# Gathers by 16 and 32 examples from joined tables, and x, its layouts and x_bd as rings of quarters

## The chip, the cores and the metric

The kernel runs on one core of a Trainium2 chip. The time is the device time of one launch in microseconds (us), and the median of several runs is quoted. Lower is better.

## What is computed

1,024 examples each look up one row of 16 floats in each of 39 tables. The 39 x 16 embeddings go through three layers of a compressed interaction network (CIN) with 128 outputs each, and the sums over the 16 columns go with 16 dense numbers through a small network of two hidden layers.

```python
e = jnp.stack([tbl_0[ids[:, 0]], ..., tbl_38[ids[:, 38]]], axis=1)      # (1024, 39, 16)
def _cin_layer(X0, Xi, W, b):                                           # Wr = W.reshape(H, 39, Fi)
    return jnp.einsum('hjk,bjd,bkd->bhd', Wr, X0, Xi) + b[None, :, None]
for W, b in Ws:                                                         # three layers, 128 outputs each
    Xi = _cin_layer(X0, Xi, W, b)
    res.append(Xi.sum(axis=2))
h = jnp.concatenate([z, dense_ctx], axis=1)                             # (1024, 400)
h = jnp.maximum(h @ W_top1 + b_top1, 0.0)
h = jnp.maximum(h @ W_top2 + b_top2, 0.0)
y = h @ W_top3
```

## The kernel before

The batch is cut into 8 tiles of 128 examples, a tile into 16 groups of 8 examples. A group holds 8 examples x 16 columns = 128 rows of work. Two groups are a pair, four groups (32 examples) a quarter. All waits and the order on each engine are written out by hand: every engine has its own program, and semaphores join them.

**x.** POOL (GpSimd) gathers the rows of one table for 128 examples with one indirect DMA (`gather`, L368), so a tile takes 39 of them. The first tile goes to `emb_first`; PE transposes it (`x_stage_one`, L715) and ACT writes it to `x_f` (`x_f_copy`, L418), 60 rows: the 39 fields and 21 of them again. Later tiles go to `emb`, SP writes the whole tile to DRAM (`turned`, L315) and reads it back turned into `x_f` (L324). Their gathers stand between POOL's additions, by the tables NOW_FIRST, NEXT_FIRST, NOW and NEXT (gathers per group).

**Layouts.** `x_lay` holds, for one quarter, six arrangements of 3 x 39 rows, each rotated, in two alternating buffers. SP fills a quarter with 18 DMAs out of `x_f` (`lay_out`, L299). For the first quarter PE makes them instead with matmuls against `spread` (`first_fill`, L732) and ACT and DVE copy them out (`first_copy`, L251). DVE multiplies them to `z` (`products`, L593), four groups ahead of the group in work, and z has room for two pairs.

**The loop** (`body` of each engine). PE makes the first layer of the next pair (`layer0`, L744, into bank `cin0`); ACT and DVE turn it into `x1_hi` and `x1_lo` (L426, L614). For the second layer PE multiplies with `w1_hi` and `w1_lo` in ten chunks of a group, three matmuls each (L753): five go to ACT, which scales them by `x_bd` (L445) for POOL to add (L381), and five to DVE, which multiplies and adds (L631) one group later. ORDER sets their places, c = 0 to 9. DVE sums to `x2` (L639), and PE multiplies that with `x_diag` (`g_matmul`, L777, two groups later, at c = 4). The third layer and the top network of a tile (L787 to L816) stand in groups 2 to 5 of the next one. `x_bd` is made by PE transposes out of `x_f` (`x_stage_two`, L723) and a copy of ACT (L464), half a tile at a time, at groups 11 and 6 (X_BD_PLACES), and SP copies it by quarters to `x_diag` with 8 DMAs (`load_diagonal`, L307).

**The order ahead of the loop.** SP loads all constants and weights in turn, w1 with L278, w2 and the top weights behind it (L279 to L287). ACT casts w1 to `w1_hi` (L544), DVE makes `w1_lo` in 20 pieces between the gathers (L679). PE runs 28 matmuls on the identity, four after each of the last seven gathers (L898). Then come the first tile's transposes, fills, copies, products and first layer, and only then the loop.

## Time and profile before

| | us |
|---|---|
| median of 3 runs (1360.95 to 1361.44) | 1361.07 |
| the profiled execution | 1360.69 |
| its span, first to last instruction | 1358.9 |
| PE busy (95% of the span) | 1295.6 |
| DVE busy (81%) | 1106.2 |
| POOL busy (78%) | 1063.7 |
| ACT busy (63%) | 856.9 |

The profiled execution took 1.8 us more than its span, and lies 0.4 us below the median. PE's granted clock over the span is 0.994 of full speed. Times in the trace are from the first instruction on. Matmuls overlap in the record, so a line's mean duration is longer than the distance from one matmul to the next; where a distance is meant, it is taken from start times.

### The profile page before, as it was taken

The page shows a single profiled execution, that of the slowest core. Times are in us where ns is not written, and L with a number is a line of the kernel's source. Part 1 is how long each engine was busy: PE and PEld are TensorE (multiplying, and loading weights), DVE is VectorE, ACT ScalarE, POOL GpSimd, SP SyncE. Part 2 cuts the span into 40 slices and gives each one's busy share as a digit, 9 for nine tenths or more (in the row PEclk, how much of TensorE's full clock was granted, in tenths as well). Part 3 has the DMA queues.
Part 4 walks back from the last instruction along what each step waited for, and adds up shares of the span by engine and source line. Part 5 has one row for each costly group of instructions (what it writes and reads, how often), then busy time and mean ns, then how long its engine had stood idle before and what let it go on. Part 6 is the DMA issues. An engine that isn't in the chain of part 4 may idle for free.

```text
span 1358.9 us, 22647 instructions
## 1 busy us (share of the span) xinstructions
PE 1295.6 (95%) x6256; PEld 1072.1 (79%) x6256; DVE 1106.2 (81%) x2849; ACT 856.9 (63%) x2855; POOL 1063.7 (78%) x850
## 2 busy tenths in 40 slices
PE   0699999999999999999999999999999999999998
PEld 0577877888888788888888888887888888888887
DVE  2269999689986999779996899968997799968984
ACT  1156766466765777567775677657675667756773
POOL 7779899679986799778996789867997789845662
PEclk9889999999999999999999999999999999999999
DMA  6121231022111221113210221112211132101000
GB/s 231 33 68 49 37 82 47 17 45 64 48 48 45 32 58 41 42 45 64 56 44 18 47 65 48 48 44 33 55 41 46 46 63 56 42 16 39 6 1 1
DMA packets 100327, 64.90 MB, mean 48 GB/s; under 512 B 70821, under 2 KB 77069, under 8 KB 99525
## 3 DMA queue, kind: packets, MB, share of 16 engines
q1 hardware_dynamic: 89513, 60.70, 16.8%
q0 software_dynamic: 10688, 2.76, 2.7%
q8 instruction: 50, 0.82, 0.3%
q14 instruction: 76, 0.62, 0.2%
HBM read 14.02 MB, written 2.24 MB: 12 GB/s over the span
## 4 chain that ended last, share of the span: by engine, by line
PE 81%; POOL 9%; DVE 5%; issue 4%; ACT 1%; DMA 0%; POOLq 0%; DVEq 0%; ACTq 0%
PE y_act L753 27%; PE y_dve L753 26%; PE cin L744 13%; PE misc L787 5%; POOL parts L381 5%; PE g_ps L777 4%; DVE parts L631 4%; POOL emb_first L368 3%; POOL emb L368 2%; PE misc L798 1%; PE misc L808 1%; PE misc L723 1%; PE misc L800 0%; PE y_dve L732 0%; DVE z L593 0%
## 5 line engine op out<-in xcount | busy, mean ns | idle before, releaser
L445 ACT ACTIVATE scaled<-y_act,x_bd 128x128 f32<-128x128 f32 x2560 | 725.7, 374 | 407.3 <-PE y_act L753 392.5
L631 DVE SCALAR_TENSOR_TENSOR parts<-y_dve,x_bd,parts 128x128 f32<-128x128 f32 x2432 | 665.7, 339 | 175.2 <-PE y_dve L753 155.2
L381 POOL TENSOR_TENSOR parts<-parts,scaled 128x512 f32<-128x512 f32 x384 | 576.5, 1501 | 113.5 <-ACT scaled L445 93.0
L368 POOL DMA_INDIRECT emb<-in_tbl,ids_tile x295 | 284.2, 963 | 51.7 <-POOL parts L381 25.2
L753 PE MATMUL y_act<-w_hi,x_hi 128*128 128x512 f32 x640 | 320.7, 501 | 1.8 <-DVE x_lo L614 1.2
L753 PE MATMUL y_dve<-w_hi,x_hi 128*128 128x512 f32 (+1 forms) x640 | 287.7, 450 | 9.4 <-DVE parts L631 8.6
L744 PE MATMUL cin<-z,w 117*128 117x256 f32 (+1 forms) x896 | 268.3, 382 | 0.0
L753 PE MATMUL y_act<-w_hi,x_lo 128*128 128x512 f32 x640 | 251.9, 394 | 0.0
L753 PE MATMUL y_act<-w_lo,x_hi 128*128 128x512 f32 x640 | 250.5, 391 | 0.0
L753 PE MATMUL y_dve<-w_hi,x_lo 128*128 128x512 f32 (+1 forms) x640 | 244.4, 382 | 0.0
L753 PE MATMUL y_dve<-w_lo,x_hi 128*128 128x512 f32 (+1 forms) x640 | 243.7, 381 | 0.0
L593 DVE TENSOR_TENSOR z<-x_lay 117x1024 f32<-117x1024 f32 x128 | 240.3, 1879 | 1.7 <-ACT x_lay L251 1.6
L381 POOL TENSOR_TENSOR parts<-scaled 128x512 f32<-128x512 f32 x128 | 165.4, 1292 | 91.2 <-ACT scaled L445 53.3
L744 PEld LDWEIGHTS cin<-z,w 117*128 117x128 f32 (+1 forms) x896 | 170.5, 191 | 33.5
L639 DVE TENSOR_REDUCE x<-parts 128x128 f32<-128x640 f32 x128 | 167.2, 1306 | 4.4
L753 PEld LDWEIGHTS y_dve<-w_hi,x_hi 128*128 128x128 f32 x640 | 120.3, 188 | 48.9 <-DVE parts L631 28.4
L753 PEld LDWEIGHTS y_act<-w_hi,x_hi 128*128 128x128 f32 x640 | 120.2, 188 | 31.9 <-ACT scaled L445 5.5
L753 PEld LDWEIGHTS y_act<-w_hi,x_lo 128*128 128x128 f32 x640 | 120.1, 188 | 27.0
L753 PEld LDWEIGHTS y_act<-w_lo,x_hi 128*128 128x128 f32 x640 | 121.0, 189 | 23.1
L753 PEld LDWEIGHTS y_dve<-w_lo,x_hi 128*128 128x128 f32 x640 | 120.9, 189 | 20.8
L753 PEld LDWEIGHTS y_dve<-w_hi,x_lo 128*128 128x128 f32 x640 | 120.1, 188 | 21.4
L434 ACT COPY g_sb<-g_ps 128x320 f32<-128x320 f32 x128 | 96.7, 756 | 8.9 <-PE g_ps L777 8.9
(90 smaller groups left out, 650.5 us busy)
## 6 DMA issues: line engine op xcount, KB each, us to landing
x_lay<-x_f SPq DMA_DIRECT2D x558, 78.0 KB
emb<-in_tbl,ids_tile POOLq DMA_INDIRECT x295
x_diag<-x_bd SPq DMA_DIRECT2D x256, 9.8 KB
g_sb<-in_w_t SPq DMA_DIRECT2D x1, 2496.0 KB, 13.1
w<-in_w_t SPq DMA_DIRECT2D x1, 2496.0 KB, 19.3
turned<-emb SPq DMA_DIRECT2D x7, 312.0 KB, 5.2
x_f<-turned SPq DMA_DIRECT2D x7, 312.0 KB
x_f<-turned SPq DMA_DIRECT2D x7, 128.0 KB
```

The source lines that it names most:

```text
L368: nc.gpsimd.indirect_dma_start(out=to[:, f * D:(f + 1) * D], out_offset=None, in_=tables[f], in_offset=bass.IndirectOffsetOnAxis(ap=indice ...
L381: nc.gpsimd.tensor_tensor(out_, a, b, ALU.add).then_inc(s_pool, 1)
L434: nc.scalar.copy(g_sb[:, :, GB * i:GB * i + GB].rearrange("k j b -> k b j"), g_ps[:, 0:GB * FJ].rearrange("k (b j) -> k b j", b=GB)).then_ ...
L445: ins = nc.scalar.activation(to[:, k * H:(k + 1) * H], y_act[(AC * i + m) % ACT_BANKS][:, k * H:(k + 1) * H], ACT.Copy, scale=x_bd[:, i, j ...
L593: nc.vector.tensor_tensor(to.rearrange("r (m n) c -> r m n c", m=NA), lay[:, 0:NA, :].unsqueeze(2).broadcast_to([KR, NA, NB, P]), lay[:, N ...
L631: nc.vector.scalar_tensor_tensor(out=acc, in0=bank[:, k * H:(k + 1) * H], scalar=x_bd[:, i, j:j + 1], in1=acc, op0=ALU.mult, op1=ALU.add). ...
L639: nc.vector.tensor_reduce(x2[:, i % 2, :], parts[:, first:first + JC + 1, :].rearrange("p s h -> p h s"), AX_X, ALU.add).then_inc(s_x2, 1)
L723: ins = nc.tensor.transpose(bank[:, k * F:(k + 1) * F], x_f[0:F, GB * g:GB * g + GB, :], ident[0:F, 0:F])
L744: ins = nc.tensor.matmul(cin0, w0[0:rows, k, :], z[0:rows, pair % 2, k, :], start=(k == 0), stop=(k == KT - 1))
L753: ins = nc.tensor.matmul(bank[:, 0:hi - lo], x[:, i % 4 * P:(i % 4 + 1) * P], w[:, lo:hi], start=(p == 0), stop=(p == 2))
L777: nc.tensor.matmul(g_ps[:, 0:GB * FJ], x2[:, i % 2, :], x_diag[:, q % 2, i % QG, :, :], start=True, stop=True).then_inc(s_g, 1)
L787: ins = nc.tensor.matmul(misc[:, 0:P], w2[:, j, :], g_sb[:, j, :], start=(j == 0), stop=(j == F - 1))
```

## The change

- The 39 tables are one table in DRAM. The host lays out the example's index and the table's first row for every gather; DVE adds them once (`rows`). A gather then fetches 8 fields of 16 examples, or 4 fields of 32. The first four units are of 16 examples with 5 gathers each, the other 30 of 32 examples with 10 each: 320 gathers in place of 312. `emb` is a ring of four quarters.
- Every unit goes through DRAM: three DMAs write it to `turned` (63 rows: the fields and 24 of them again), one reads 39 rows to `x_f` (60 for the first two units), and the 18 layouts are read from `turned` too, with no use of `x_f` (`write_turned`, `read_x_f`, `read_lays`). Only the first quarter's layouts are still made by PE.
- POOL issues 23 gathers ahead of its loop, and then 4, 3 and from there on 3, 2, 3, 2, ... per group until all are issued.
- `x_bd` is made by quarters, with 4 transposes and one copy each: quarter 0 of the next tile at group 13, quarters 1, 2 and 3 of this one at groups 1, 6 and 9.
- w1 is loaded in four pieces by ACT's queue at the start and cast in four; its low part is made in three stretches (5, 5 and 10 pieces), the last of them behind the second pair's products. w2 and the top weights are loaded by ACT at group 3 of the first tile (`load_late`).
- PE's matmuls on the identity run after gathers 3 to 14 (48 of them). Its loop begins behind the fills of the second unit.
- In the first tile, DVE makes the products of groups 4 to 11 at the places in PRODUCTS_FIRST and PRODUCTS_LATER, later than four groups ahead.

```diff
-X_BD_PLACES = [11, 6]
...
-AHEAD = 18
...
+PRODUCTS_FIRST = {2: 5, 4: 7, 6: 9, 7: 11}
+PRODUCTS_LATER = {1: 4, 3: 6, 5: 8, 6: 10}
+X_BD_PLACES = [13, 1, 6, 9]
...
-NOW_FIRST = [2, 3, 2, 3, 3, 2, 3, 3, 0, 0, 0, 0, 0, 0, 0, 0]
-NEXT_FIRST = [0, 0, 0, 0, 0, 0, 0, 0, 0, 3, 3, 3, 3, 3, 3, 4]
-NOW = [3, 2, 3, 3, 3, 3, 0, 0, 0, 0, 0, 0, 0, 0, 0, 0]
-NEXT = [0, 0, 0, 0, 0, 0, 0, 3, 2, 3, 2, 3, 2, 3, 2, 2]
+W1_EARLY, W1_MIDDLE = 5, 10
+WARM_FROM, WARM_TO, WARM_STEP = 3, 15, 4
+AHEAD = 23
+GATHERS = [4, 3] + [3, 2] * (TILES * GPT // 2 - 1)
...
+        def write_turned(eng, u, which):
+            unit = UNITS[u]
+            last = unit.gathers - 1
+            row, g0, n, parts_ = [(0, 0, last, P), (last * unit.fields, last, 1, (F - last * unit.fields) * unit.nb),
+                                  (F, 0, WRAPPED // unit.fields, P)][which]
+            frm = emb[0:parts_, unit.slot, unit.col + g0 * D:unit.col + (g0 + n) * D].rearrange("p (g d) -> p g d", d=D)
+            eng.dma_start(turned_at(u, row, [[D, parts_], [P * D, n], [1, D]]), frm).then_inc(s_turned, 16)
+        def read_x_f(eng, u, n, written):
+            unit = UNITS[u]
+            b = unit.b0 % P
+            eng.dma_start(x_f[0:n, b:b + unit.nb, :].rearrange("f b d -> f (b d)"),
+                          turned_at(u, 0, [[unit.row, n], [1, unit.row]])).then_inc(written, 16)
...
+        def read_lays(eng, u, written):
+            unit = UNITS[u]
+            c, q = unit.b0 % (QG * GB) * D, unit.b0 // (QG * GB)
+            for n, rotations in enumerate(ROTATIONS):
+                for k, r in enumerate(rotations):
+                    eng.dma_start(x_lay[k * F:(k + 1) * F, q % 2, n, c:c + unit.row],
+                                  turned_at(u, r, [[unit.row, F], [1, unit.row]])).then_inc(written, 16)
...
+            def fetch_first(unit):
+                sp.wait_ge(s_gather_first[unit], 16 * UNITS[unit].gathers)
+                for which in range(1 if unit == 0 else TURNS):
+                    write_turned(sp, unit, which)
+                sp.wait_ge(s_turned, 16 * TURNS * (unit + 1))
+                read_x_f(sp, unit, WRAP if unit < UPQ else F, s_xf_first[unit])
+                if unit >= UPQ:
+                    read_lays(sp, unit, s_lay_first[unit - UPQ])
+            def fetch(t, q):
+                n = QUARTERS * t + q
+                u = n + FIRST_UNITS - 2
+                sp.wait_ge(s_gather[n % RING], 16 * GQ * ((n - n % RING) // RING + (n % RING > 1)))
+                for which in range(TURNS):
+                    write_turned(sp, u, which)
+                sp.wait_ge(s_turned, turns_done(n))
+                wait(sp, s_xf, t, 16 * QUARTERS, 16 * (q - 2))
+                wait(sp, s_xt, t, QUARTERS, q + 1 - QUARTERS)
+                read_x_f(sp, u, F, s_xf)
             def lay_out(t, q):
+                fetch(t, q)
                 wait(sp, s_z, t, GPT, QG * (q - 1))
-                if q == 0:
-                    wait(sp, s_xf, t, XF, XF)
-                cols = x_f[:, :, :].rearrange("f b d -> f (b d)")[:, q * QC:(q + 1) * QC]
-                for n, rotations in enumerate(ROTATIONS):
-                    for k, r in enumerate(rotations):
-                        sp.dma_start(x_lay[k * F:(k + 1) * F, q % 2, n, :], cols[r:r + F, :]).then_inc(s_lay[q % 2], 16)
+                read_lays(sp, QUARTERS * t + q + FIRST_UNITS - 2, s_lay[q % 2])
...
-            def turn(t):
...
-                wait(sp, s_gather, t, 16 * F, 0)
-                wait(sp, s_lay[0], t, 16 * LAYOUTS * QUARTERS // 2, -16 * LAYOUTS)
-                sp.dma_start(turned.rearrange("f b d -> b f d"),
-                             emb[:, :].rearrange("b (f d) -> b f d", d=D)).then_inc(s_turned, 16)
-                load_ids(t + 1)
...
                     lay_out(t + 1, 0)
                 load_diagonal(t, 3)
                 if not last:
                     lay_out(t + 1, 1)
...
+            def gather(n):
+                q = n // GQ
+                if n % GQ == 0 and q >= RING:
+                    pool.wait_ge(s_turned, turns_done(q - RING))
+                nc.gpsimd.indirect_dma_start(
+                    out=emb[:, q % RING, n % GQ * D:(n % GQ + 1) * D], out_offset=None, in_=tables,
+                    in_offset=bass.IndirectOffsetOnAxis(ap=rows[:, n:n + 1], axis=0),
+                    engine_sem=s_issued if n < AHEAD else None,
+                ).then_inc(s_gather_first[n // UNITS[0].gathers] if q < 2 else s_gather[q % RING], 16)
...
+                        k = GATHERS[GPT * t + i]
+                        for n in range(done + k * (m - 1) // POOL_STEPS, done + k * m // POOL_STEPS):
+                            if n < ALL_GATHERS:
+                                gather(n)
...
+            for n in range(AHEAD):
+                gather(n)
...
+            def x_bd_copy(t, q):
+                wait(act, s_xt, t, QUARTERS, q + 1)
+                g0 = QG * q
+                wait(act, s_scaled, t, GPT * AC, AC * (g0 + QG - GPT))
+                wait(act, s_steps, t, GPT * STEPS, STEPS * (g0 + QG - GPT))
+                wait(act, s_diag[q % 2], t, 16 * GB * QUARTERS // 2, 16 * GB * (q // 2 + 1 - QUARTERS // 2))
+                nc.scalar.copy(x_bd[:, g0:g0 + QG, :],
...
+                    if first and i == 3:
+                        load_late()
...
+            w1_high(0)
+            act.wait_ge(s_gather_first[0], 16 * UNITS[0].gathers)
+            for which in (1, 2):
+                write_turned(act, 0, which)
+            w1_high(1)
+            for m in (0, 2):
+                act.wait_ge(s_spread, m + 1)
+                first_copy(nc.scalar.copy, m, s_first_act)
+            w1_high(2)
+            w1_high(3)
             act.wait_ge(s_const, 16 * 6)
-            for i in range(0, ZLEAD, PAIR):
-                for m in (0, 2) if i == 0 else (4,):
-                    act.wait_ge(s_spread, m + 1)
-                    first_copy(nc.scalar.copy, m, s_first_act)
-                if i == PAIR:
-                    x1_high(0, 0)
-            act.wait_ge(s_top, 16 * 6)
+            x1_high(0, 0)
...
-                wait(dve, s_lay[q % 2], t, 16 * LAYOUTS * QUARTERS // 2, 16 * LAYOUTS * (q // 2 + q % 2))
+                if t == 0 and q == 0:
+                    dve.wait_ge(s_first_act, 2 + i // PAIR * 2)
+                    dve.wait_ge(s_first_dve, 1 + i // PAIR)
+                elif t == 0 and q == 1:
+                    dve.wait_ge(s_lay_first[i // PAIR - UPQ], 16 * LAYOUTS)
...
+                    if first and i < 2 * ZLEAD:
+                        if i in PRODUCTS_FIRST:
+                            products(t, PRODUCTS_FIRST[i])
+                    elif not (last and i + ZLEAD >= GPT):
                         products(t, i + ZLEAD)
...
+                    if first and i in PRODUCTS_LATER:
+                        products(t, PRODUCTS_LATER[i])
...
+            for n in range(WARM_FROM, WARM_TO):
                 pe.wait_ge(s_issued, n)
                 for k in range(WARM_STEP):
                     nc.tensor.matmul(y_dve[1][:, 0:P], ident[:, :], ident[:, :], start=True, stop=True)
-            pe.wait_ge(s_gather_first, 16 * F)
...
-            for m in range(len(first_banks)):
+            pe.wait_ge(s_xf_first[0], 16)
+            for m in range(FILLS // 2):
                 first_fill(m)
...
+            for k in range(KT):
+                layer0(0, 0, k)
+            x_two_waits(0, 0)
+            x_stage_two(0, 0)
             pe.wait_ge(s_first_act, 1)
             pe.wait_ge(s_first_dve, 1)
-            for half in range(2):
-                x_stage_two(0, half, two_banks[half])
-            pe.wait_ge(s_w0sum, 1)
...
+            for m in range(FILLS // 2, FILLS):
+                first_fill(m)
             tiles(pe, body)
```

SP's program around one quarter in the middle of a tile, before. `x_lay` is filled as soon as z is far enough, `turned` and `x_f` serve a whole tile.

```order
L299 DMA x_lay<-x_f 39x512 x18
L315 DMA turned<-emb 128x39x16
L267 DMA ids_tile<-in_ids 128x39
L328 DMA out_y<-x_f 1x128
L333 DMA dense<-in_dense_t 16x128
L307 DMA x_diag<-x_bd 16x4x39 x8
L324 DMA x_f<-turned 39x2048
```

The same place now: each quarter has its own write to DRAM and its own read of `x_f` ahead of its 18 layouts.

```order
L311 DMA turned<-emb 128x9x16
L311 DMA turned<-emb 96x16
L311 DMA turned<-emb 128x6x16
L317 DMA x_f<-turned 39x512
L326 DMA x_lay<-turned 39x512 x18
L400 DMA out_y<-x_f 1x128
L405 DMA dense<-in_dense_t 16x128
L395 DMA x_diag<-x_bd 16x4x39 x8
```

So the layouts of a quarter moved behind a DMA that waits for that quarter's gathers and a DMA that waits for the write.

DVE's program in groups 0 to 2 of the first tile, before. L593 are the products of group 4 (in group 0), then 5 and 6, each right behind or ahead of the first four additions.

```order
L606 TENSOR_REDUCE res<-cin 128x16
L593 TENSOR_TENSOR z<-x_lay 117x8x128
L631 SCALAR_TENSOR_TENSOR parts<-y_dve,x_bd,parts 128x128 x4
L593 TENSOR_TENSOR z<-x_lay 117x8x128
L631 SCALAR_TENSOR_TENSOR parts<-y_dve,x_bd,parts 128x128 x4
L614 SCALAR_TENSOR_TENSOR x_lo<-cin,b_sb,x_hi 128x256
```

The same engine now, from the end of group 1 (L711 sums group 0): the products of group 4, and in group 2 those of group 5.

```order
L711 TENSOR_REDUCE x<-parts 128x128
L665 TENSOR_TENSOR z<-x_lay 117x8x128
L703 SCALAR_TENSOR_TENSOR parts<-y_dve,x_bd,parts 128x128 x4
L665 TENSOR_TENSOR z<-x_lay 117x8x128
L703 SCALAR_TENSOR_TENSOR parts<-y_dve,x_bd,parts 128x128 x15
```

The products of group 5 moved from group 1 to group 2, where PE's first layer of groups 4 and 5 stands.

## Rows read from the trace of the kernel before

**Rows 1.** The page: the chain that ended last, by engine.

```profile
PE 81%; POOL 9%; DVE 5%; issue 4%; ACT 1%; DMA 0%; POOLq 0%; DVEq 0%; ACTq 0%
```

**Rows 2.** Windows: length, busy of PE, PEld, DVE, ACT, POOL, then clock, DMA share, GB/s.

```profile
10.00:20.00 10.00, 0.00 (x0) 0.00 (x0) 1.09 (x1) 2.02 (x1) 7.56 (x9) 1.00 0.99 392
...
60.00:70.00 10.00, 10.00 (x37) 7.68 (x35) 3.54 (x4) 1.76 (x3) 7.82 (x8) 0.50 0.42 108
```

**Rows 3.** The chain that ended last, in order: start, us, what; the first tile's start.

```profile
2.84 1.09 POOL emb_first L368
...
50.92 2.27 DMA emb_first<-in_tbl,ids_first
...
77.08 0.95 PE y_act L753 x3
```

**Rows 4.** Timeline before the loop: start, us, engine, instructions, [idle before <- releaser].

```profile
58.04 5.47 PE L732 MATMUL y_dve<-x_f,scaled 60*117 60x256 f32 x12 [2.42 <-ACT x_f L418]
...
60.19 0.59 ACT L251 COPY x_lay<-y_dve 117x512 f32<-117x512 f32 x1 [2.20 <-PE y_dve L732]
...
70.23 5.68 PE L744 MATMUL cin<-z,w 117*128 117x256 f32 x14
...
72.12 2.36 DVE L593 TENSOR_TENSOR z<-x_lay 117x1024 f32<-117x1024 f32 x2
```

**Rows 5.** Timeline of SP's DMA issues (SPq): start, us of issuing, line.

```profile
5.29 0.92 SPq L279 DMA_DIRECT2D w<-in_w_t  x1
...
22.39 0.51 SPq L287 DMA_DIRECT2D wt_dense<-in_wt  x1
...
58.02 14.35 SPq L299 DMA_DIRECT2D x_lay<-x_f  x18
```

**Rows 6.** Timeline, groups 0 and 1 of the third tile.

```profile
387.35 0.60 PE L744 MATMUL cin<-z,w 117*128 117x256 f32 x2
...
388.19 1.63 DVE L593 TENSOR_TENSOR z<-x_lay 117x1024 f32<-117x1024 f32 x1
...
395.98 0.96 POOL L368 DMA_INDIRECT emb<-in_tbl,ids_tile  x1 [0.16 <-POOL parts L381]
...
397.56 1.79 DVE L593 TENSOR_TENSOR z<-x_lay 117x1024 f32<-117x1024 f32 x1
```

**Rows 7.** Timeline: PE's g_ps in groups 11 and 3; then 11, 13, 15, 1, 3.

```profile
179.89 0.70 PE L777 MATMUL g_ps<-x_diag,x 128*128 128x320 f32 x2
...
265.06 0.70 PE L777 MATMUL g_ps<-x_diag,x 128*128 128x320 f32 x2
...
343.30 0.70 PE L777 MATMUL g_ps<-x_diag,x 128*128 128x320 f32 x2
...
361.85 0.70 PE L777 MATMUL g_ps<-x_diag,x 128*128 128x320 f32 x2
...
379.60 0.70 PE L777 MATMUL g_ps<-x_diag,x 128*128 128x320 f32 x2
...
397.69 0.70 PE L777 MATMUL g_ps<-x_diag,x 128*128 128x320 f32 x2
...
423.99 0.70 PE L777 MATMUL g_ps<-x_diag,x 128*128 128x320 f32 x2
```

**Rows 8.** Lines alone: ns min/median/max; landing of `turned` (L315), of gathers (L368).

```profile
L299 SPq DMA_DIRECT2D x_lay<-x_f x558: 743/743/1577, 58.0 to 1233.5; - x186
...
L324 SPq DMA_DIRECT2D x_f<-turned x21: 317/349/501, 159.5 to 1103.4; - x21
...
DMA to landing us min/median/max: 5.2/5.2/5.3
...
DMA to landing us min/median/max: 2.3/2.9/9.5
```

**Rows 9.** The page's DMA issues: KB each, median us from issue to landing.

```profile
scaled<-in_spreads SPq DMA_DIRECT2D x1, 164.5 KB, 4.7
...
dense<-in_dense_t SPq DMA_DIRECT2D x8, 8.0 KB, 2.0
```

More of the change, by code:

```diff
@@ L24 @@
 from contextlib import ExitStack
+from typing import NamedTuple
 import concourse.bass as bass
@@ L48, with fields, gathers, row @@
 LAYOUTS = (NA + NB) * SPK
+RING = 4
+WRAPPED = 24
+TURNED_ROWS = F + WRAPPED
+TURNS = 3
+FIRST_UNITS = 4
+UPQ = 2
+class Unit(NamedTuple):
+    first: int
+    b0: int
+    nb: int
+    slot: int
+    col: int
+    offset: int
+    @property
+    def fields(self):
+        return P // self.nb
+    @property
+    def gathers(self):
+        return -(-F // self.fields)
+    @property
+    def row(self):
+        return self.nb * D
+def make_units():
+    units, first, b0, offset = [], 0, 0, 0
+    while b0 < B:
+        nb = QG * GB // (UPQ if len(units) < FIRST_UNITS else 1)
+        q = b0 // (QG * GB)
+        unit = Unit(first, b0, nb, q % RING, first % (-(-F * QG * GB // P)) * D, offset)
+        units.append(unit)
+        first, b0, offset = first + unit.gathers, b0 + nb, offset + TURNED_ROWS * unit.row
+    return units, first, offset
+UNITS, ALL_GATHERS, TURNED = make_units()
+GQ = UNITS[-1].gathers
 NDENSE, N1, N2 = 16, 512, 256
@@ L338, in body @@
                 lay_out(t, 3)
-                if not first and not last:
-                    turn(t + 1)
                 if not first:
@@ L383, in body @@
             def body(t, first, last):
-                now, ahead = (NOW_FIRST, NEXT_FIRST) if first else (NOW, NEXT)
-                done, begun = F - sum(now), 0
                 for i in range(GPT):
                     total = slabs(i).rearrange("p s h -> p (s h)")
-                    if not last and ahead[i] and begun == 0:
-                        gather_waits(t + 2)
+                    done = AHEAD + sum(GATHERS[0:GPT * t + i])
                     wait(pool, s_x2, t, GPT, i - 1)
@@ L528, in body @@
                                 g_copy(t - 1, GPT - 2 + i)
-                    if i == X_BD_PLACES[1] and not first:
-                        x_bd_copy(t, 1)
+                    for q in range(1, QUARTERS):
+                        if i == X_BD_PLACES[q]:
+                            x_bd_copy(t, q)
                     if i == X_BD_PLACES[0] and not last:
@@ L862, in body @@
                         if c == 6:
-                            if i == X_BD_PLACES[1] and not first:
-                                x_two_waits(t, 1)
+                            for q in range(1, QUARTERS):
+                                if i == X_BD_PLACES[q]:
+                                    x_two_waits(t, q)
                             if i == X_BD_PLACES[0] and not last:
```

281 lines of the change are left out of this document (126 added, 155 removed).

## The prediction

> **What bounds the kernel now.** I read the page's chain first, then the start in order of time, and last the pace of PE in the loop. PE holds 81% of the chain that ended last, POOL 9%, DVE 5% [rows 1]. The POOL share is the start: 39 gathers follow each other from 2.84 us to 50.92 us, one every 48.08 / 38 = 1.265 us, and the last lands at 53.2; PE's first chunk of the second layer stands only at 77.08 [rows 3]. Nothing else works at that time that would have to come before. From there on PE sets the pace. Its g_ps matmuls, one per group, show it: two groups take 379.60 - 361.85 = 17.75 us, or 18.09 us, and groups 2 and 3, which carry the third layer of the tile before, 26.30 us [rows 7]. In the first tile the same stretch from group 11 to group 3 takes 265.06 - 179.89 = 85.17 us, in a later one 423.99 - 343.30 = 80.69 us [rows 7]. There the gathers stand with three and four per group instead of two and three, so POOL is the late one where six go into a pair, and five per pair fit. The loop thus has a PE with little idle time, behind which DVE and POOL lie close.
>
> **The start.** This is where the change earns. The index sums need two loads of 160 KB in place of one of 19.5 KB, and one DVE operation, and a load of 164.5 KB landed 4.7 us after its issue, a small one after 2.0 [rows 9]. So I put the first gather at 4.9 us instead of 2.84 (3.5 to 6.3). At 1.265 us each, the fifth begins at 10.0. Gathers land 2.3 to 9.5 us after their start, median 2.9 [rows 8], so the first unit is in at 12.9; the write to DRAM, for which I take 3.0 us (a whole tile takes 5.2 us [rows 8]), and a read of 2.4 us, a small landing and 0.4 us of issuing [rows 8, 9], bring its x_f at 18.3 us. But PE's own program holds it longer: its matmuls on the identity wait for gather 14, issued at 4.9 + 13 x 1.265 + 0.95 = 22.3, and the last four take up to the 1.2 us between two gathers. PE begins the fills at 23.5. Then, in a row: three fills of four records, at 5.47 / 12 = 0.456 us each in the rows at half clock, and half of it at full clock (2.7 to 5.5 us); a copy of 0.6; two products, 2.36; the first layer, 5.68 us at half clock or 2.9 at full [rows 4]; four transposes, 0.4; three more fills (2.7 to 5.5). That ends at 23.5 + 2.7 + 0.6 + 2.4 + 2.9 + 0.4 + 2.7 = 35.2 us all at full clock, and at 43.6 all at half. In the row of before the granted clock was 0.50 in the stretch from 60 to 70 us [rows 2], after PE had idled 2.42 us ahead of the fills [rows 4]. Now PE is busy right up to its fills but idles some 3 us during copy and products, so I take it that the fills run at full clock and part of the rest at half: first chunk at 38 us. Term: 77.1 - 38 = **39 us gained** (33 to 42).
>
> In those ten microseconds 2.5 MB of w1 travel too, on ACT's queue. Before, the DMA engines were 0.99 busy from 10 to 20 us [rows 2]; if the fifth gather needs the 9.5 us that the slowest took [rows 8], x_f is there at 24.9 and the sum is 1.4 us worse. The Trainium skill ("DMA: Bandwidth & Descriptors", Issuing engines are not separate DMA queues) says that DMAs started from several engines run on the same 16 DMA engines and interleave. By that rule w1 on ACT's queue delays the gathers as it would on SP's, and the sum would be the worse one.
>
> **The loop of the first tile.** Four things change.
> - POOL has five gathers in every pair of groups instead of six in the later ones. The 85.17 us become 80.7: **4.5 us gained** (3 to 5).
> - The products of groups 5, 7 and 9 now stand in the group in which PE needs them. In that group PE comes to the first layer at 387.35 in the row, and DVE, whose products stand behind its first four additions, would be done at 388.19 + 1.63 = 389.82 [rows 6]. PE waits 2.5 us, three times: **7.5 us lost** (0, if DVE runs ahead there, to 10).
> - ACT issues seven DMAs ahead of group 3. On SP the same seven and one of the ids took from 5.29 to 22.9 us, behind w1, and one issue that does not wait costs 0.9 us for the big ones [rows 5] and about 0.4 for the small: 17.6 us at the upper end, 4.3 at the lower. Here w1 is long in and 3.8 MB instead of 6.3 MB are queued; I take 8 us. Of these about 3 us lie in ACT's idle time of a group (37% of 9 us). What is queued behind is the scaling of group 3, for which PE waits after two chunks, and POOL behind it: **5 us lost** (1 to 14).
> - DVE's ten pieces of w1_lo and the products of groups 2 and 3 now stand inside group 0. I put **1 us** for it (0 to 3): DVE's first chunk of the loop is only due 8.7 us after PE's first.
>
> **The loop of the other tiles.** The matmuls are the same. The transposes for x_bd are 16 per tile as before, in four lots of 4. POOL has five gathers in all pairs, where it had none to five. A pair with four took 17.75 us, one with five 18.09 [rows 7]. In a tile two or three of the light pairs change, so **3.5 us lost** over seven tiles (0 to 6).
>
> The open question is the layouts. Before, SP waited for nothing but room in x_lay. Now every quarter has a chain: the last of its ten gathers is issued at the end of a group's additions on POOL; DVE needs the layouts in the products three groups on. In the rows the gather of 395.98 ends at 396.94 and the products behind the same group stand at 397.56, so the distance is 0.6 us plus two groups, 18.1: 18.7 us, and about 1 us more until PE feels it [rows 6, 7]. Into these must go: 1.9 us landing (2.9 from the start [rows 8]), three writes of 2,016 pieces of 64 bytes (a tile's 4,992 take 5.2 us [rows 8], a small one 2.0 [rows 9]; in proportion 3.4), the read of x_f 0.4, 18 layouts, 1.9 us until the last has landed, and 0.2 for semaphores: 7.8 us and 18 issues. The issue of a layout out of SBUF takes 743 ns, 14.35 / 18 = 0.80 us apart [rows 5, 8]. For one out of DRAM to 39 rows of SBUF there is a nearest row: x_f out of `turned`, 349 ns [rows 8], so 0.40 apart. I take this one, as its source, its destination and its 39 rows are those of the new layouts: 7.8 + 7.2 = 15.0 us of 18.7. The chain fits with 3.7 us to spare, and costs **nothing**.
>
> The sum against the profiled execution of 1360.7 us: -39 - 4.5 + 7.5 + 5 + 1 + 3.5 = -26.5, or **1334 us**. That execution lies 0.4 us below the median of the runs shown, which I neglect.
>
> **Rivals.**
> - *The layouts come late in every tile.* If an issue from DRAM takes the 0.80 us of the rows out of SBUF, the chain is 7.8 + 14.4 = 22.2 us against 19.7, at which PE feels it. That is 2.5 us for quarter 1, about 2.3 for quarter 0 and 2 for quarter 3, whose windows have slightly longer groups; quarter 2 has groups 2 and 3 in its window and is never late. Some 6.8 us per tile, 51 us in all, and in the first tile the first diagonals come 8 us late, since SP issues two times 18 layouts ahead of them: 1334 + 59 = **1393 us**, slower than before. It decides from (19.7 - 7.8) / 18 = 0.66 us per layout on; between 0.66 and 0.80 the loss grows from 0. The 743 ns that do not vary speak for a fixed price of the instruction, and the 349 ns for a lower one with DRAM on one side. Gathers that land late (up to 9.5 us [rows 8]) would have the same effect now and then.
> - *ACT's late loads block it.* With the 17.6 us of SP's rows [rows 5], PE loses 14 us instead of 5, and together with half-clock fills in the start (5 us) the time is **1348 us**. For it: the issues behind big loads did wait before. Against: less is queued.
> - *Nothing of the new stalls.* If DVE runs ahead enough in the first tile and the loads cost ACT only what it has idle, 7.5 + 4 us come back: **1322 us**. Against it is the order on DVE, which leaves no room in these groups.
> - *The time stays.* Only if the chain of the layouts is late by 1 us per quarter; there is no other place for 26 us.
>
> **How the numbers follow.** Forecast, 1326 to 1342: 0.50. Without new stalls, 1315 to 1326: 0.14. ACT blocked, or the start at half clock, 1342 to 1358: 0.16. Within 0.2% (2.7 us, about what a measurement of this kernel can tell from no change): 0.04. Layouts late, above 1364: 0.16. So faster 0.80, same 0.04, slower 0.16. The range from 1317 to 1360 leaves out the slower case and a sliver below, 0.18.
>
> **What would show it.** The first second-layer chunk stands at about 38 us and PE's granted clock is near 1 there. SP's issues of the layouts are 0.4 us apart, and DVE's products wait for no DMA in the loop. In groups 2, 4 and 6 of the first tile PE waits about 2.5 us for DVE's products. At group 3 ACT issues for some 8 us. A later tile takes 158.9 to 159.5 us. Layouts 0.8 us apart, or products that wait for x_lay once per quarter, would prove me wrong, and a first chunk beyond 42 us would take the gain back in part.

## The result and the profile after

The changed kernel takes 1350.18 us (median of 4 runs, 1348.88 to 1353.15), the kernel before 1361.01 us in the same comparison. The ratio is 0.9924, with a 95% interval of 0.9906 to 0.9941. So it is faster, but by 10.8 us and not by the 26.5 of the forecast. Its profiled execution took 1353.15 us, the slowest of the four, with a span of 1351.1 us. Where profiles are set against each other below, that execution is meant, and it stands 3 us above its median.

The page of after, its chain by engine and its busy time, against [rows 1]:

```profile
PE 1307.2 (97%) x6280; PEld 1077.0 (80%) x6280; DVE 1077.1 (80%) x2846; ACT 856.6 (63%) x2873; POOL 1048.8 (78%) x836
...
PE 92%; DVE 3%; issue 1%; POOL 1%; DMA 1%; ACTq 1%; ACT 1%; SPq 0%; DVEq 0%; POOLq 0%
```

POOL's 9% of the chain, the 39 gathers of the start, are gone, as meant. What took their place stands in the chain in order of time (start, us, what). Here it is from PE's first work to DVE's first chunk of the loop:

```profile
5.60 11.07 DMA parts<-in_b
16.68 0.04 issue
16.72 13.68 PE y_dve L988 x96
30.40 2.79 PE y_dve L808 x12
...
36.34 6.31 PE cin L820 x14
...
47.59 1.22 DVE z L665
48.81 9.20 DVE w_lo L744 x9
```

L988 is the matmuls on the identity (96 records for 48 of them), L808 the fills, L820 the first layer, L665 the products, L744 `w1_lo`. Three things stand in it. PE starts its identity matmuls only when the last constant has landed, 11.07 us after its issue. They then need 13.68 us of their own. And nine of DVE's ten late pieces of `w1_lo` are part of the chain.

The timeline of after, where the forecast had named times. The first row is the load of the ids and bases as DVE sees it, then come the first gather, the first layer and the first second-layer chunk (L829; before: 77.08 [rows 3]):

```profile
7.76 0.49 DVE L748 CUSTOM_DVE_ANT_0 rows<-ids_sb,bases_sb 128x640 uint16<-128x640 uint16 x1 [7.76 <-DMA bases_sb<-in_bases]
...
8.54 1.09 POOL L438 DMA_INDIRECT emb<-in_tables,rows  x1 [8.09 <-DVE rows L748]
...
36.34 6.31 PE L820 MATMUL cin<-z,w 117*128 117x256 f32 x14 [3.16 <-DVE z L665]
...
45.72 0.50 PE L829 MATMUL y_act<-w_hi,x_hi 128*128 128x512 f32 x1
```

The start thus gained 77.08 - 45.72 = 31.4 us. The first tile then gave much of it back. The same timeline, PE's waits in groups 2, 4 and 6, and ACT in group 3:

```profile
70.98 1.22 PE L820 MATMUL cin<-z,w 117*128 117x256 f32 x2 [5.18 <-DVE z L665]
...
80.64 4.89 ACTq L604 DMA_DIRECT2D bt_sb<-in_bt  x1
...
103.21 0.70 PE L820 MATMUL cin<-z,w 117*128 117x256 f32 x2 [2.53 <-DVE z L665]
...
125.36 1.22 PE L820 MATMUL cin<-z,w 117*128 117x256 f32 x2 [2.58 <-DVE z L665]
```

Windows of after (length, busy of PE, PEld, DVE, ACT, POOL, then the granted clock of TensorE as a share of full speed, DMA share, GB/s):

```profile
60.00:70.00 10.00, 5.12 (x21) 3.35 (x19) 9.96 (x23) 4.33 (x17) 9.20 (x9) 1.00 0.04 5
70.00:80.00 10.00, 9.02 (x28) 7.22 (x29) 4.33 (x14) 2.89 (x9) 5.96 (x5) 0.66 0.60 134
80.00:90.00 10.00, 3.68 (x16) 2.72 (x15) 3.06 (x8) 1.79 (x8) 1.52 (x2) 0.86 0.96 333
90.00:100.00 10.00, 10.00 (x36) 7.75 (x35) 6.29 (x19) 6.74 (x24) 7.06 (x6) 0.80 0.39 101
100.00:110.00 10.00, 7.47 (x26) 5.68 (x26) 5.61 (x16) 3.87 (x13) 7.20 (x5) 0.83 0.03 2
...
120.00:130.00 10.00, 7.42 (x22) 5.26 (x21) 6.30 (x14) 4.27 (x17) 7.07 (x5) 0.74 0.28 58
```

In the stretch from 60 to 70 us PE is busy for 5.12 of 10 us, and in the one behind it the granted clock is 0.66. Of the two levels, 2.4 and 1.2 GHz, the lower one thus held for most of the stretch from 70 to 80 us. So a wait is paid twice, in its length and in the matmuls behind it; e8 below tests that.

To say where time went I use three marks that every profile has: the first second-layer chunk, PE's g_ps matmul of group 3 in the second tile (265.06 before [rows 7], 256.21 after), and the end of the span. All columns but the medians come from one profiled execution each. They carry a spread of their own: e2, e3 and e8 change nothing ahead of the first chunk, and it stands at 44.0, 43.3 and 45.2 in them, against 45.7 in after.

| us | median | first chunk | from there to group 3 of tile 2 | rest |
|---|---|---|---|---|
| before | 1361.0 | 77.1 | 188.0 | 1093.8 |
| after | 1350.2 | 45.7 | 210.5 | 1094.9 |
| e1: 20 identity matmuls | 1343.6 | 39.0 | 208.5 | 1096.1 |
| e2: late loads on SP | 1340.1 | 44.0 | 200.0 | 1095.2 |
| e3: products in usual groups | 1338.4 | 43.3 | 196.4 | 1094.8 |
| e4: w1 behind the ids | 1350.5 | 44.1 | 210.0 | 1094.9 |
| e8: waits filled | 1344.0 | 45.2 | 202.7 | 1095.3 |
| e11: start filled | 1348.7 | 43.0 | 209.3 | 1094.8 |
| e5: e1 + e2 + e3 | 1323.8 | 37.4 | 188.7 | 1095.3 |
| e9: e5 and w1 whole ahead | 1323.0 | 38.5 | 187.0 | 1096.6 |
| e10: e9 and fillers | 1320.3 | 36.2 | 187.1 | 1095.0 |

The last column lies between 1093.8 and 1096.6 everywhere, so nearly all of it is decided in the first 265 us. Between the first two marks the forecast stood at 188.0 - 4.5 + 7.5 + 5 + 1 = 197, and the profile shows 210.5.

### The profile page after: what moved, and what is told of

Same layout as the page of the kernel before. It is cut to its first block, busy times and chain, and to the rows that moved or that the text cites. A ratio compares the mean times of both kernels' runs of the same rounds, so it can differ in the third digit from the quotient of the medians.

```text
span 1351.1 us, 22904 instructions
## 1 busy us (share of the span) xinstructions
PE 1307.2 (97%) x6280; PEld 1077.0 (80%) x6280; DVE 1077.1 (80%) x2846; ACT 856.6 (63%) x2873; POOL 1048.8 (78%) x836
## 4 chain that ended last, share of the span: by engine, by line
PE 92%; DVE 3%; issue 1%; POOL 1%; DMA 1%; ACTq 1%; ACT 1%; SPq 0%; DVEq 0%; POOLq 0%
PE y_act L829 32%; PE y_dve L829 30%; PE cin L820 14%; PE misc L874 5%; PE g_ps L863 5%; DVE parts L703 2%; PE misc L886 1%; PE y_dve L988 1%; POOL parts L447 1%; PE misc L896 1%; DVE z L665 1%; PE misc L799 1%; DMA parts<-in_b 1%; DVE w_lo L744 1%; PE misc L888 0%
## 5 line engine op out<-in xcount | busy, mean ns | idle before, releaser
L438 POOL DMA_INDIRECT emb<-in_tables,rows x320 | 308.8, 965 | 61.9 <-POOL parts L447 27.3
L829 PE MATMUL y_act<-w_hi,x_hi 128*128 128x512 f32 x640 | 325.4, 508 | 7.0 <-ACT scaled L497 7.0
L829 PE MATMUL y_dve<-w_hi,x_hi 128*128 128x512 f32 (+1 forms) x640 | 288.0, 450 | 1.9 <-DVE parts L703 1.9
L820 PE MATMUL cin<-z,w 117*128 117x256 f32 (+1 forms) x896 | 272.4, 387 | 13.5 <-DVE z L665 13.5
L829 PE MATMUL y_act<-w_hi,x_lo 128*128 128x512 f32 x640 | 253.0, 395 | 0.0
L829 PE MATMUL y_act<-w_lo,x_hi 128*128 128x512 f32 x640 | 251.9, 394 | 0.0
L829 PE MATMUL y_dve<-w_hi,x_lo 128*128 128x512 f32 (+1 forms) x640 | 245.4, 383 | 0.0
L829 PE MATMUL y_dve<-w_lo,x_hi 128*128 128x512 f32 (+1 forms) x640 | 244.7, 382 | 0.0
L820 PEld LDWEIGHTS cin<-z,w 117*128 117x128 f32 (+1 forms) x896 | 172.5, 194 | 49.2 <-DVE z L665 11.9
L665 DVE TENSOR_TENSOR z<-x_lay 117x1024 f32<-117x1024 f32 x128 | 208.0, 1626 | 1.6 <-ACT x_lay L334 1.6
L711 DVE TENSOR_REDUCE x<-parts 128x128 f32<-128x640 f32 x128 | 166.7, 1303 | 4.4
L829 PEld LDWEIGHTS y_act<-w_hi,x_hi 128*128 128x128 f32 x640 | 120.8, 189 | 41.5 <-ACT scaled L497 15.2
L829 PEld LDWEIGHTS y_dve<-w_hi,x_hi 128*128 128x128 f32 x640 | 120.9, 189 | 36.0 <-DVE parts L703 14.7
L829 PEld LDWEIGHTS y_act<-w_hi,x_lo 128*128 128x128 f32 x640 | 120.8, 189 | 27.3
L829 PEld LDWEIGHTS y_act<-w_lo,x_hi 128*128 128x128 f32 x640 | 121.7, 190 | 21.7 <-issue 0.6
L829 PEld LDWEIGHTS y_dve<-w_lo,x_hi 128*128 128x128 f32 x640 | 121.5, 190 | 21.7
L829 PEld LDWEIGHTS y_dve<-w_hi,x_lo 128*128 128x128 f32 x640 | 120.7, 189 | 21.7
## 6 DMA issues: line engine op xcount, KB each, us to landing
w<-in_w_t ACTq DMA_DIRECT2D x1, 2496.0 KB, 11.2
```

The costliest lines, as they stand in the source:

```text
L438: nc.gpsimd.indirect_dma_start(out=emb[:, q % RING, n % GQ * D:(n % GQ + 1) * D], out_offset=None, in_=tables, in_offset=bass.IndirectOffs ...
L665: nc.vector.tensor_tensor(to.rearrange("r (m n) c -> r m n c", m=NA), lay[:, 0:NA, :].unsqueeze(2).broadcast_to([KR, NA, NB, P]), lay[:, N ...
L711: nc.vector.tensor_reduce(x2[:, i % 2, :], parts[:, first:first + JC + 1, :].rearrange("p s h -> p h s"), AX_X, ALU.add).then_inc(s_x2, 1)
L820: ins = nc.tensor.matmul(cin0, w0[0:rows, k, :], z[0:rows, pair % 2, k, :], start=(k == 0), stop=(k == KT - 1))
L829: ins = nc.tensor.matmul(bank[:, 0:hi - lo], x[:, i % 4 * P:(i % 4 + 1) * P], w[:, lo:hi], start=(p == 0), stop=(p == 2))
```

## The experiments

Each kernel below is the changed kernel with the edit shown. The kernel before took 1359.6 to 1360.4 us beside them, and 1361.0 beside after. So a difference of 1 to 2 us between two of these kernels is not settled by their medians.

### The start: too many matmuls on the identity (e1)

```diff
-WARM_FROM, WARM_TO, WARM_STEP = 3, 15, 4
+WARM_FROM, WARM_TO, WARM_STEP = 3, 8, 4
```

> Only the number of PE's matmuls on the identity changes: after gathers 3 to 7 (20 of them) instead of 3 to 14 (48). In the changed kernel they begin at 16.72 us, when the last constant is in, run back to back for 13.68 us and end at 30.4, while x_f of the first unit was issued at 19.46 and lands 1.8 us later. Theory 'PE holds itself': the fills begin at about 22.5 us and the first second-layer chunk comes about 8 us earlier than 45.72, so 1350 becomes 1342 to 1344, less where the later units' data then bind. Rival 'the data bind anyway' (second unit's x_f lands at 27.4, products and w1 behind it): less than 2 us.

Measured: 1343.6 us (1342.7 to 1345.4), ratio 0.9877 [0.986, 0.9893], 6.6 us less than after. The first chunk stands at 38.96. Everything behind it moved along, the waits in the loop too. The timeline of e1:

```profile
23.73 2.85 PE L808 MATMUL y_dve<-x_f,scaled 60*117 60x256 f32 x12
...
29.73 6.26 PE L820 MATMUL cin<-z,w 117*128 117x256 f32 x14 [3.16 <-DVE z L665]
```

The fills begin 6.6 us earlier, which is the gain. So x_f, which in after was read at 19.5 us and landed 1.8 later, had been waiting for PE.

### The start: w1 beside the ids (e4)

```diff
+                if n == 0:
+                    act.wait_ge(s_ids, 32)
                 act.dma_start(w1_raw[:, cols], w1_t[:, cols]).then_inc(s_w1[n], 16)
```

> ACT issues its four loads of w1 only when the indices and the first rows are in. Theory 'w1 delays the indices': the sum of indices, at 7.76 us before, comes at about 4.5 us and the first gather at about 5.3 instead of 8.54. The total changes by less than 2 us, since PE's matmuls on the identity still end at 30 us or where the last constant lands, some 3 us sooner or later. Rival 'the two loads of 160 KB are slow by themselves': the first gather stays at 8 us or later.

Measured: 1350.45 us, ratio 0.9926 [0.991, 0.9943], no change. The timeline of e4:

```profile
3.48 0.49 DVE L750 CUSTOM_DVE_ANT_0 rows<-ids_sb,bases_sb 128x640 uint16<-128x640 uint16 x1 [3.48 <-DMA bases_sb<-in_bases]
...
4.26 1.09 POOL L438 DMA_INDIRECT emb<-in_tables,rows  x1 [3.81 <-DVE rows L750]
...
16.24 4.00 PE L990 MATMUL y_dve<-ident 128*128 128x128 f32 x17 [16.24 <-DMA parts<-in_b]
```

Two readings. The 2.5 MB of w1 did delay the bases: without them DVE starts at 3.48 us instead of 7.76, and the first gather at 4.26 instead of 8.54. And the time does not show it: PE still waits for the constants until 16.24, so the first gather was not on the path. The first chunk stands 1.6 us earlier than in after, which is within the spread of kernels with the same start. PE waits there for six constants, of which these matmuls read only `ident`; that one was issued at 1.69 in after and landed 7.8 us later. No run lets them begin behind `ident` alone. The Trainium skill ("DMA: Bandwidth & Descriptors", Issuing engines are not separate DMA queues) says that DMAs of different engines interleave on the same 16 DMA engines. This pair of rows agrees: w1 stood on ACT's queue and the bases on SP's, and 4.3 us were lost between them. The gathers themselves landed 2.3, 2.5 and 6.5 us after their start in after (least, median, longest), so the rule bit one load earlier than I had applied it.

### ACT's late loads (e2)

The seven issues of `load_late` move from ACT in group 3 to SP, behind the second `load_diagonal` of the first tile.

```diff
                 load_diagonal(t, 1)
+                if first:
+                    load_late()
...
-                    if first and i == 3:
-                        load_late()
```

> The seven late loads (w2 and the top weights) are issued by SP behind the first diagonals of the first tile, not by ACT at group 3. ACT's queue spent 78.07 to 88.1 us on them, and PE waited 6.32 us for the scaling behind it at a granted clock of 0.86 and 0.80. Theory 'ACT blocked': 8 to 10 us less, 1340 to 1342, and g_ps of group 2 to 3 come back to 10 us apart from 20.1. Rival 'the DMA traffic itself hurts' (0.96 busy in that stretch): less than 3 us.

Measured: 1340.07 us (1339.2 to 1343.7), ratio 0.9858 [0.9838, 0.9878], 10.1 us less than after. What the loads had done on ACT stands in these rows of after, beside the 4.89 us above:

```profile
88.20 2.17 ACT L497 ACTIVATE scaled<-y_act,x_bd 128x128 f32<-128x128 f32 x8 [9.00 <-issue]
...
89.40 0.79 PE L829 MATMUL y_act<-w_hi,x_hi 128*128 128x512 f32 x1 [6.32 <-ACT scaled L497]
...
90.51 1.28 POOL L447 TENSOR_TENSOR parts<-scaled 128x512 f32<-128x512 f32 x1 [8.84 <-issue]
```

ACT scales nothing for 9.00 us, PE waits 6.32 for it, and the clock is 0.80 in the ten microseconds behind. On SP one of the same issues takes 3.84 us too, and nobody waits for it:

```profile
86.24 0.83 SPq L412 DMA_DIRECT2D wt_sb<-in_wt  x1
87.11 3.84 SPq L413 DMA_DIRECT2D bt_sb<-in_bt  x1
```

### The first tile's late products (e3)

```diff
-                    if first and i < 2 * ZLEAD:
-                        if i in PRODUCTS_FIRST:
-                            products(t, PRODUCTS_FIRST[i])
-                    elif not (last and i + ZLEAD >= GPT):
+                    if not (last and i + ZLEAD >= GPT):
                         products(t, i + ZLEAD)
...
-                    if first and i in PRODUCTS_LATER:
-                        products(t, PRODUCTS_LATER[i])
```

> DVE's products stand four groups ahead in the first tile too, as in the kernel before; the two tables of places are gone. In the changed kernel PE waits 5.18, 2.53 and 2.58 us for products at its first layer of groups 2, 4 and 6, and the granted clock falls to 0.66 to 0.83 behind each. Theory 'late products, made dearer by the clock': 12 to 16 us less, 1334 to 1338, of which some 10 us are the waits and the rest the clock. Rival 'DVE only moves its lateness' (its two products of group 0 and 1 then delay the first additions): 0 to 4 us less. Layouts of groups 6 and 7 land at 53 us, ahead of group 2, so they do not bind.

Measured: 1338.43 us (1336.2 to 1340.2), ratio 0.9845 [0.9829, 0.9862], 11.8 us less. Timeline of e3, PE's only waits between 55 and 100 us:

```profile
60.08 0.78 PE L824 MATMUL y_dve<-w_hi,x_hi 128*128 128x512 f32 x1 [2.88 <-DVE parts L703]
62.28 0.69 PE L824 MATMUL y_dve<-w_hi,x_hi 128*128 128x384 f32 x1 [0.57 <-DVE parts L703]
83.15 0.80 PE L824 MATMUL y_act<-w_hi,x_hi 128*128 128x512 f32 x1 [5.52 <-ACT scaled L497]
```

The three waits for products, 5.18, 2.53 and 2.58 us, are gone. One of 2.88 us in group 1 came, where DVE is late with its first chunks, with a clock of 0.66 in the window from 60 to 70 us, and ACT's is still there. By the marks the stretch fell from 210.5 to 196.4 us, more than the 10.3 us of the waits.

### The wait or the clock behind it (e8)

Matmuls on the identity into an unused part of a bank are put where PE waited, ahead of the first layer in groups 2, 4 and 6.

```diff
+                        if first and c == 4 and i in (2, 4, 6):
+                            for _ in range(18 if i == 2 else 8):
+                                nc.tensor.matmul(misc[:, 3 * P:4 * P], ident[:, :], ident[:, :], start=True, stop=True)
```

> The changed kernel with PE's waits of groups 2, 4 and 6 of the first tile filled: 18, 8 and 8 more matmuls on the identity ahead of the first layer, about 5.1, 2.3 and 2.3 us of work, into unused columns. The waits stay; only what PE does in them changes. Theory 'the clock makes them dearer': the granted clock stays at 1.00 where it was 0.66 (70 to 80 us) and 0.74 (120 to 130 us), PE's matmuls behind the waits are 0.6 us per pair instead of 1.22, and 3 to 7 us come back: 1343 to 1347. Rival 'the wait is the whole cost': 1350 to 1352.

Measured: 1343.97 us (1341.5 to 1345.5), ratio 0.9879 [0.9858, 0.9901], 6.2 us less than after, with no useful work moved. Windows of e8:

```profile
70.00:80.00 10.00, 9.23 (x40) 7.44 (x40) 6.02 (x18) 2.90 (x9) 7.03 (x6) 1.00 0.70 200
80.00:90.00 10.00, 4.28 (x10) 3.21 (x11) 2.18 (x9) 3.69 (x13) 2.54 (x2) 0.66 0.99 304
...
100.00:110.00 10.00, 10.00 (x46) 8.35 (x45) 5.82 (x18) 6.20 (x21) 7.12 (x7) 1.00 0.04 4
...
120.00:130.00 10.00, 10.00 (x46) 8.17 (x47) 6.57 (x18) 5.50 (x19) 6.53 (x7) 1.00 0.52 137
```

Of the waits 1.19, 0.74 and 0.82 us are left. The clock is 1.00 behind all three places, where it was 0.66, 0.83 and 0.74 in after, and still 0.66 where ACT's stall stayed unfilled. PE does the same useful work and 34 matmuls in vain besides, and the kernel is faster. So some 6 us of after are the clock that fell behind the three waits. That the 11.8 us of e3 split in the same way, 6 for the clock and the rest for the waits, is argued and not measured, since e3 brought a wait of its own.

### The same at the start (e11)

```diff
             for m in range(FILLS // 2):
                 first_fill(m)
+            for _ in range(18):
+                nc.tensor.matmul(misc[:, 3 * P:4 * P], ident[:, :], ident[:, :], start=True, stop=True)
             pe.wait_ge(s_w0sum, 1)
```

> The changed kernel, with 18 matmuls on the identity (some 0.17 us each) between PE's first fills and the first layer of pair 0, where PE waited 3.16 us for the products and then ran its 14 matmuls in 6.31 us at a granted clock near 0.5. Nothing of the result changes. Theory (the granted clock falls behind PE's wait there too, and the start owes about 3 us of its shortfall to it): the 14 matmuls take about 3.2 us, the first chunk stands at about 42.6 us instead of 45.7, and the time is 1347 us, 3 us under the changed kernel's. Rival (the clock there has another cause, such as the fills themselves or the DMA traffic): the 14 matmuls still take 6.3 us and the time stays at 1350.

Measured: 1348.7 us (1346.0 to 1348.8), ratio 0.9908 [0.9893, 0.9923]. Timeline of e11:

```profile
32.73 4.29 PE L993 MATMUL misc<-ident 128*128 128x128 f32 x36
36.85 3.19 PE L820 MATMUL cin<-z,w 117*128 117x256 f32 x14
```

The 14 matmuls of the first layer take 3.19 us instead of 6.31, and the clock is 1.00 from 30 to 40 us where it was 0.80. So the wait had lowered the clock there, and not the fills or the DMA traffic. The first chunk stands at 43.0 instead of 45.7, but e3 has it at 43.3 with the start left alone. From the start of the fills to the first chunk it is 13.05 us, against 15.39 in after, 15.21 in e2 and 14.76 in e3. That is some 2 us and not the 3.1 of the layer, because 18 fillers take 4.29 us, longer than the 3.16 that they cover. In the time 1.5 us are left, and the interval overlaps that of after, so the size is not settled.

### Do the three parts add up? (e5)

e1, e2 and e3 together.

> The three undone at once: 20 identity matmuls instead of 48, the late loads on SP, the products four groups ahead. Alone they gave 1343.6, 1340.1 and 1338.4 against 1350.2, so 6.6, 10.1 and 11.8 us. If the three causes are separate, they add up to 28.5: 1321.7. If they share a stall (POOL and ACT start late behind the earlier start, the first diagonals bind group 2), 1326 to 1332.

Measured: 1323.79 us (1323.2 to 1324.7), ratio 0.9738 [0.9721, 0.9755]. The three gains alone sum to 6.6 + 10.1 + 11.8 = 28.5 and would give 1321.7; 26.4 arrived, which the intervals do not tell from the sum. The window of e5 in which the late loads now travel:

```profile
80.00:90.00 10.00, 10.00 (x46) 8.38 (x45) 8.54 (x24) 6.58 (x22) 9.31 (x9) 1.00 1.00 375
```

The DMA engines are full, and PE is busy all the time. It was the issuing engine that the loads had cost, not the bandwidth.

### w1 made whole ahead of the loop (e9)

e5, with all 20 pieces of `w1_lo` ahead of the first products, and the wait of e4.

```diff
-W1_EARLY, W1_MIDDLE = 5, 10
+W1_EARLY, W1_MIDDLE = 10, 20
...
+            for n in range(W1_EARLY):
+                w1_low(n)
             dve.wait_ge(s_const, 16 * 6)
...
-            w1_high(0)
+            for n in range(W1_LOADS):
+                w1_high(n)
```

> As e5_all, and w1 loaded behind the indices as in e4_ids_first, and its high and low parts made before the first unit's fills instead of in three stretches up to group 0. In the changed kernel the last ten pieces of w1_lo took 9.82 us beside POOL's additions, where the other ten took 3.4, and DVE's first additions waited behind them. Theory 'w1_lo beside POOL costs': 3 to 6 us less than e5_all. Rival 'PE does not feel it': the same as e5_all within 2 us.

Measured: 1322.98 us (1322.1 to 1324.0), ratio 0.9727 [0.971, 0.9745], not to be told from e5. Ten pieces of `w1_lo`, in after inside group 0 and in e9 ahead of the loop:

```profile
48.72 9.82 DVE L744 TENSOR_TENSOR w_lo<-g_sb,w_hi 128x256 fp32r<-128x256 f32 x10
```

```profile
17.78 3.44 DVE L739 TENSOR_TENSOR w_lo<-g_sb,w_hi 128x256 fp32r<-128x256 f32 x10
```

The same ten cost 9.82 us beside POOL's additions and 3.44 where POOL only issues gathers, 0.98 against 0.34 each. The Trainium skill ("SBUF — State Buffer", SBUF: two separate sides) says that an operation of VectorE with two SBUF inputs and one of GpSimd that reads SBUF lock each other out of a port pair that they share, for the whole instruction. The rows agree in kind: `w1_lo` has two such inputs, and each piece takes 0.64 us more beside additions of 1.29 us. By the marks this made the stretch 1.7 us shorter, while the first chunk stood 1.1 us later. The time moved by 0.8, within the intervals.

### The layouts: which price decides (e7)

From quarter 2 on the 18 layouts are read from `x_f` in SBUF instead of `turned` in DRAM, behind the read of `x_f` (60 rows).

```diff
-                read_lays(sp, QUARTERS * t + q + FIRST_UNITS - 2, s_lay[q % 2])
+                sp.wait_ge(s_xf, 16 * (QUARTERS * t + q - 1))
+                cols = x_f[:, :, :].rearrange("f b d -> f (b d)")[:, q * QC:(q + 1) * QC]
+                for n, rotations in enumerate(ROTATIONS):
+                    for k, r in enumerate(rotations):
+                        sp.dma_start(x_lay[k * F:(k + 1) * F, q % 2, n, :], cols[r:r + F, :]).then_inc(s_lay[q % 2], 16)
```

> The changed kernel, but the layouts of every quarter from the third on are read out of x_f in SBUF, as before the change, behind the read of x_f (60 rows). This is the case of the slower rival. In the changed kernel a quarter's writes start at 521.04, its layouts take 7.39 us to issue, and the products behind them start at 538.45. Out of SBUF 18 issues took 14.35 us, and the landing of x_f (1.8 us) is added: the last layout lands at about 542.4, some 4 us after the products are due. Theory 'price of the issue decides': three quarters per tile are late by 2 to 4 us, 1350 becomes 1400 to 1420, and DVE waits for x_lay. Rival 'there is room anyway': within 5 us of 1350.

Measured: 1429.18 us (1420.9 to 1440.0, 5 runs), ratio 1.051 [1.0489, 1.0532]. First SP's issues of one quarter in after (L311 the writes, L317 the read of x_f, L326 the layouts, L395 the diagonal), then those of e7 with a wait of DVE:

```profile
521.04 1.50 SPq L311 DMA_DIRECT2D turned<-emb  x3
524.14 0.30 SPq L317 DMA_DIRECT2D x_f<-turned  x1
524.49 7.39 SPq L326 DMA_DIRECT2D x_lay<-turned  x18
...
538.45 1.61 DVE L665 TENSOR_TENSOR z<-x_lay 117x1024 f32<-117x1024 f32 x1
```

```profile
572.18 2.82 DVE L669 TENSOR_TENSOR z<-x_lay 117x1024 f32<-117x1024 f32 x1 [4.99 <-DMA x_lay<-x_f]
...
599.85 14.31 SPq L391 DMA_DIRECT2D x_lay<-x_f  x18
```

18 layouts out of SBUF need 14.31 us of SP, out of DRAM 7.39. In e7 DVE waits for `x_lay` 21 times, 86.1 us in all, and in after never: the issues end at 531.88 there and the products come at 538.45. If a layout lands like the read of `x_f`, 1.8 us after its issue began, some 5 us are to spare. This is the rival "layouts late" built on purpose. It cost 79 us over after, where the rival had 59 and the expectation 50 to 70. The layouts of e7 also wait for the read of `x_f`, which the rival did not have; how much of the surplus that is was not measured.

### The best version (e10)

e9, with the 18 fillers of e11 and 12 more in group 1, ahead of the place where PE waited 2.33 us.

> The version that was best so far (20 identity matmuls, late loads on SP, products in their usual groups, all of w1 made ahead of the loop, ids first), with the same 18 matmuls on the identity between the first fills and the first layer, and 12 more in group 1 where PE waited 2.33 us for DVE's first chunk. Theory (each wait of PE near the start costs its clock as well as its length): first chunk at about 35.5 us instead of 38.5, the granted clock near 1.0 from 30 to 60 us, and 1323 - 3 - 1.5 = 1318.5 us. Rival (behind group 1 DVE is the late engine, so that an earlier PE only waits longer for it): the first chunk comes 3 us earlier but the wait in group 1 grows to some 4 to 5 us, and the time stays between 1321 and 1323.

Measured: 1320.33 us (1319.5 to 1322.0), ratio 0.9713 [0.9699, 0.9726], 40 us less than the kernel before and 30 less than after. The first chunk is at 36.2 us, the longest wait of PE between 40 and 100 us is 0.62, and the clock is 1.00 in every window from 20 to 90 us:

```profile
25.91 4.29 PE L989 MATMUL misc<-ident 128*128 128x128 f32 x36
30.03 3.19 PE L813 MATMUL cin<-z,w 117*128 117x256 f32 x14
...
56.22 0.50 PE L822 MATMUL y_dve<-w_hi,x_hi 128*128 128x512 f32 x1 [0.62 <-DVE parts L703]
```

Against e9 the step is 2.7 us, with intervals that overlap. Of the rival, that an earlier PE only waits longer for DVE, a part is true. The 12 fillers of group 1 take 2.84 us and 0.62 of waiting are left, together 3.5 us without useful work where e9 had 2.33. That the stretch to group 3 is still no longer than in e9 (187.1 against 187.0) fits a clock of 1.00 from 50 to 60 us, where e9 had 0.83.

## Why the prediction was right in sign and wrong in size

Most of the shortfall arose behind the start: 13.5 us in the first tile's stretch, against 7.6 at the start. Its causes are two terms that were too small, the late products and ACT's late loads, and one that the sum did not have inside the loop, the clock behind PE's waits.

**What bounds the kernel, and where the gain comes from: right.** The start gave the gain, PE sets the pace behind it, and a later tile takes 415.09 - 256.21 = 158.9 us as before.

**The start, 39 us: wrong, 31.4.** The failed step is "its matmuls on the identity wait for gather 14, issued at 22.3". Gather 14 stood at 25.37 in after and was issued by 26.3, and PE was later than that: it started its 48 matmuls only at 16.72, behind the constants, and they need 13.68 us in a row. e4 shows that the first gather was not to blame, since 4.3 us there changed nothing. e1 shows that the matmuls were: 28 fewer gave 6.6 us back. Of the 7.6 us the fills make up 6.8: they began at 30.33 and not at 23.5. (In e2, e3 and e8, which share this start, the first chunk misses the forecast by 5.3 to 7.2 us.) That the first layer might run at 1.2 GHz I had weighed and split in the middle; it did so in full (6.31 us; 3.19 in e11). The fills ran at full speed, 2.85 us, as forecast.

**The pace of POOL in the first tile, 4.5 us: right.** Group 11 to group 3 takes 256.21 - 175.43 = 80.8 us, forecast 80.7.

**The late products, 7.5 us: right in mechanism, too small.** Three waits came where they were named. Two had the named length (2.53 and 2.58), the one of group 2 was 5.18. DVE reached the products that PE needed at 65.44 and 68.67 only, its first chunks having come late behind `w1_lo`. What the term left out besides is the clock: taken back, it is worth 11.8 us (e3), and filling the three waits alone gave 6.2 (e8).

**The late loads, 5 us: right in mechanism, too small.** ACT issued from 78.07 to 88.1, so 10 us against 8 estimated. PE waited 6.32 for it and ran behind it at a clock of 0.80. Taken back, it is worth 10.1 us (e2). The rival "ACT blocked, or the start at half clock" at 1348 us thus came nearest to the time, with parts of both its causes. That nearness is partly luck: it had 14 us for ACT's loads, which are worth 10.1 in e2, and no more than the forecast for the products.

**`w1_lo` in group 0, 1 us: not isolated.** Between the first chunk and group 3 of tile 2 the profile lost 210.5 - (188.0 - 4.5) = 27.0 us. Alone, e3 takes back 14.1 of them and e2 10.5, but the two are not independent: in e5, which has both and e1, 188.7 - 183.5 = 5.2 stay. e9 takes back 1.7 of these, which is the nearest to a price of `w1_lo` and lies within the 0 to 3 of the forecast. The other 3.5 no run explains in full; e9 still has a wait of 2.33 us in group 1. And the reason given, that DVE's first chunk is only due 8.7 us after PE's first, was too easy: the ten pieces took 9.82 us and DVE's first chunk came at 58.47.

**The heavier pairs of the later tiles, 3.5 us: wrong, next to nothing.** The rest of the span grew by 1.1 us, of which 0.9 fell in one tile once; the other tiles take the 158.9 us of before. POOL's extra gathers fit beside PE there.

**The layouts, nothing: right.** 7.39 / 18 = 0.41 us per issue, forecast 0.40, and no wait of DVE. e7, with issues 0.80 us apart and the extra wait for `x_f`, is slower than the kernel before, as the rival had it.

Between the profiled executions the terms add up: 7.6 us at the start, 13.5 in the first tile, and 2.4 back in the rest are 18.7 us, against 1353.15 - 1334.2 = 18.9.

## What to carry to other kernels

- Price a wait of PE twice: its length, and the matmuls behind it at the lower clock. Where useful work can't be moved into it, matmuls that nobody reads can be worth their place: in e8 they gave 6.2 us. Make them no longer than the wait.
- Warm-up work is a cost as soon as the start behind it gets shorter. When a chain is cut, ask of each fixed block on the waiting engine when it begins and how long it takes in a row.
- A DMA costs the engine that issues it. Put loads on the queue of an engine for which nobody waits (10.1 us in e2), and take the price of an issue from the nearest row: for these 39 rows it was 0.41 us out of DRAM and 0.80 out of SBUF.
